# Cross-attention and feed-forward layer: the roundings of Q, K and the hidden chunks change engines

### What is the reference?

```python
x = x + xattn(layernorm(x), ctx, mask, Wq, bq, Wk, bk, Wv, bv, Wo, bo)   # softmax(q k^T / 4 + mask) v
x = x + ffn(layernorm(x), w1, b1, w2, b2)

def ffn(x, w1, b1, w2, b2):          # binarize(w) = mean|w| per row * sign(w)
    h = gelu(x @ binarize(w1).T + b1)
    return h @ binarize(w2).T + b2
```

### What does the change do?

For the next batch, VectorE makes the high part of Q and of every K piece itself, ahead of the low part, and ScalarE no longer takes part. In turn ScalarE makes the high part of each feed-forward chunk, in its own order directly behind that chunk's gelu, and VectorE only the low part. The wait for the previous stacks moves from ScalarE to VectorE with the high parts. The prologue and the second pass that a flag can ask for keep their form, but for a counter.

```diff
@@ ScalarE, iteration
                     exps(n, 4, 35)
-                    stacks_built(n)
-                    k_high(n + 1, 0, bank[0])
                     exps(n, 35, 41)
                 else:
                     exps(n, 0, 41)
-                if not last:
-                    if not first:
-                        stacks_built(n)
-                    q_high(n + 1, 0, bank[1])
                 exps(n, 41, 44)
                 if first:
-                    q_high(n + 1, 1, bank[1])
                     exps(n, 44, 46)
-                    k_high(n + 1, 1, bank[1])
                     exps(n, 46, 48)
-                    k_high(n + 1, 2, bank[1])
                     exps(n, 48, 64)
...
                     for c in range(CT):
                         split_y(p, c, half_slot(2, c))
-                    q_high(n + 1, 1, half_slot(0, 0))
-                    k_high(n + 1, 0, bank[1])
                     nc.scalar.activation(act_idle, zero[:], ACT.Gelu)
-                    gelu(p, 0)
-                    gelu(p, 1)
-                    k_high(n + 1, 1, bank[1])
-                    for m in range(2, HC):
+                    for m in range(HC):
                         gelu(p, m)
+                        high(p, m)
                     nc.scalar.activation(act_idle, zero[:], ACT.Exp)
                     exps(n, 44, 46)
-                    k_high(n + 1, 2, bank[1])
                     exps(n, 46, 64)
@@ VectorE
+            def stacks_built(b):
+                for g in range(NG):
+                    dve.wait_ge(stack_ready[g], stacked(g, b))
+
+            def q_both(b, t, src):
+                dve.wait_ge(q_ready, 2 * b + t + 1)
+                nc.vector.tensor_scalar(q_split[:, 0, t, :].bitcast(F32R), src, bq_s[:, t:t + 1], None, ALU.add
+                                        ).then_inc(q_hi, 1)
+                q_low(b, t, src)
...
             def low(b, m):
-                dve.wait_ge(hh_ready, HC * (b - (NB - 2)) + m + 1)
+                dve.wait_ge(hh_ready, HC * b + m + 1)
@@ VectorE, iteration
                 if first:
-                    k_low(n + 1, 0, bank[0])
+                    stacks_built(n)
+                    k_both(n + 1, 0, bank[0])
                 else:
                     take_o(p, 1, bank[0])
                 take_odd(n, 1)
                 if not first:
                     norm_y(p, 2 * p + (3 if last else 4))
                 if not last:
-                    q_low(n + 1, 0, bank[1])
+                    if not first:
+                        stacks_built(n)
+                    q_both(n + 1, 0, bank[1])
...
                 if first:
-                    q_low(n + 1, 1, bank[1])
+                    q_both(n + 1, 1, bank[1])
                 elif not last:
-                    q_low(n + 1, 1, half_slot(0, 0))
-                    k_low(n + 1, 0, bank[1])
+                    q_both(n + 1, 1, half_slot(0, 0))
+                    k_both(n + 1, 0, bank[1])
                 if not first and not last:
-                    split_h(p, 0)
-                    split_h(p, 1)
-                if not last:
-                    k_low(n + 1, 1, bank[1])
+                    low(p, 0)
+                    low(p, 1)
+                if not last:
+                    k_both(n + 1, 1, bank[1])
                 if not first and not last:
                     for m in range(2, HC):
-                        split_h(p, m)
+                        low(p, m)
                     output(p)
                 if not last:
-                    k_low(n + 1, 2, bank[1])
+                    k_both(n + 1, 2, bank[1])
```

More of the change, by code:

```diff
@@ L750, in k_high @@
                                      bias=bk_s[:, t:t + 1]).then_inc(k_hi, 1)
-            def stacks_built(b):
-                for g in range(NG):
-                    act.wait_ge(stack_ready[g], stacked(g, b))
             def exps(n, first, end):
@@ L1320, in _ @@
                 counted_loop(NB, EXACT_DONE, exact_batch)
-FAST_DONE, EXACT_DONE = 45, 39
+FAST_DONE, EXACT_DONE = 37, 39
 def _rows(w):
```

### What does the profiler show before the change?

One profiled execution on the slowest core, in us unless ns is written; L12 is line 12 of the kernel. 1 busy time (PEld: TensorE's weight loads), 2 busy tenths in 40 slices (PEclk: granted clock), 3 DMA queues, 4 the chain that ended last, 5 costly groups with the idle time before them and its releaser, 6 DMA issues.

```text
span 760.6 us, 16312 instructions
## 1 busy us (share of the span) xinstructions
PE 739.2 (97%) x5994; PEld 345.9 (45%) x5994; DVE 465.0 (61%) x936; ACT 597.1 (79%) x679; POOL 16.8 (2%) x21
## 2 busy tenths in 40 slices
PE   9899899999999999999999999999999999999995
PEld 6533233373334733346333653337433373333475
DVE  4551585458844687257863578645884468636875
ACT  3489688968898688985889778895889868899763
POOL 0000000000000000000000000000000000000000
PEclk9999999999999999999999999999999999999998
DMA  8994588335880378613894248923497037871001
GB/s 267 170 241 95 119 192 151 94 56 144 194 168 22 55 185 188 151 24 74 174 196 111 43 126 176 152 83 55 138 198 160 0 55 181 177 169 56 1 1 57
DMA packets 42193, 93.21 MB, mean 123 GB/s; under 512 B 10928, under 2 KB 23728, under 8 KB 38832
## 3 DMA queue, kind: packets, MB, share of 16 engines
q1 hardware_dynamic: 42032, 92.52, 54.1%
q10 hardware_dynamic: 128, 0.26, 0.3%
HBM read 38.21 MB, written 4.19 MB: 56 GB/s over the span
## 4 chain that ended last, share of the span: by engine, by line
issue 96%; PE 2%; DVE 1%; POOL 0%; ACT 0%; POOLq 0%; ACTq 0%
PE slot L380 1%; PE bank L391 1%; POOL rstd L281 0%; PE slot L391 0%; DVE ctx_s L916 0%; DVE x_parts L1043 0%; DVE ctx_s L1063 0%; DVE ctx_s L1074 0%; POOLq L283 0%; ACT hf L771 0%; DVE h_parts L1057 0%; ACT h_parts L778 0%; PE bank L336 0%; ACT x_parts L765 0%; POOLq L281 0%
## 5 line engine op out<-in xcount | busy, mean ns | idle before, releaser
L761 ACT ACTIVATE probs<-slot 128x1024 f32<-128x1024 f32 x512 | 484.2, 1031 | 60.6 <-PE slot L356 48.7
L367 PE MATMUL bank<-probs,v_aug 128*32 128x512 f32 x2048 | 244.1, 598 | 1.7 <-DVE k_split L947 1.6
L356 PE MATMUL slot<-q_stack,k_stack 64*128 64x512 f32 x1024 | 188.7, 448 | 7.5 <-ACT probs L761 5.2
L356 PEld LDWEIGHTS slot<-q_stack,k_stack 64*128 64x128 f32 x1024 | 82.4, 184 | 173.4 <-ACT probs L761 140.3
L367 PEld LDWEIGHTS bank<-probs,v_aug 128*32 128x32 f32 x2048 | 55.0, 109 | 117.1 <-issue 88.2
L771 ACT ACTIVATE hf<-slot,b_s,alpha 128x512 f32<-128x512 f32 x64 | 49.0, 775 | 34.3 <-DVE h_parts L1052 28.3
L380 PE MATMUL slot<-x_parts,w_sign 128*128 128x512 f32 x256 | 72.3, 414 | 0.7 <-DVE x_parts L1043 0.7
L320 PE MATMUL bank<-wv,ctx_s 128*32 128x256 f32 x1024 | 64.8, 389 | 0.0
L391 PEld LDWEIGHTS slot<-w_sign,h_parts 128*128 128x128 f32 x448 | 58.5, 188 | 6.2 <-DVE h_parts L1052 2.2
L391 PE MATMUL slot<-w_sign,h_parts 128*128 128x256 f32 x448 | 61.2, 283 | 0.0
L311 PE MATMUL bank<-ctx_s,wk 128*32 128x512 f32 (+1 forms) x232 | 53.0, 596 | 1.6 <-DVE q_split L940 0.9
(11 more groups left out here) (125 smaller groups left out, 546.2 us busy)
## 6 DMA issues: line engine op xcount, KB each, us to landing
k_stack<-k_split SPq DMA_DIRECT2D x200, 128.0 KB, 4.3
q_stack<-q_split SPq DMA_DIRECT2D x252, 64.0 KB, 2.5
stage<-in_mask SPq DMA_DIRECT2D x16, 512.0 KB, 4.0
xnT<-in_mask SPq DMA_DIRECT2D x16, 512.0 KB, 5.4
ctx_s<-in_ctx_t SPq DMA_DIRECT2D x7, 1024.0 KB, 4.8
k_stack<-k_split SPq DMA_DIRECT2D x112, 64.0 KB, 2.3
xn<-in_x SPq DMA_DIRECT2D x9, 512.0 KB, 3.7
y<-in_x SPq DMA_DIRECT2D x7, 512.0 KB, 4.8
```

The source lines that it names most:

```text
L356: last = nc.tensor.matmul(slot[e % 3][:, a * S:(a + 1) * S], k_stack[ROWS * a:ROWS * (a + 1), p, kc * P:(kc + 1) * P], q_stack[ROWS * a:RO ...
L367: last = nc.tensor.matmul(bank[g % 2][32 * h:32 * h + 32, :], v_aug[:, kc, g % 2, (g // 2) * GH + h, :], probs[:, e % 8, (h % 2) * S:(h % ...
L761: nc.scalar.activation(probs[:, e % 8, :], slot[e % 3][:], ACT.Exp, scale=SCALE).then_inc(exp_done, 1)
```

### What were the times without the change?

| | |
|---|---|
| time, median of 3 runs | 762.72 us (761.48 to 763.42) |
| the profiled execution's own time | 762.36 us |
| its span | 760.6 us |
| TensorE (PE) busy | 739.2 us, 97% |
| ScalarE (ACT) busy | 597.1 us, 79% |
| VectorE (DVE) busy | 465.0 us, 61% |
| granted TensorE clock, mean | 0.995 |

### Faster or slower?

Run time stayed within half a per cent, up by 0.26%.

| | before | after |
|---|---|---|
| time, median of 17 runs each | 762.58 us | 764.28 us |
| ratio, 95% interval | | 1.0026 (1.0015 to 1.0038) |
| span of the profiled execution | 760.6 us | 762.7 us |

The account below looks back on a forecast made before the run. The prediction took TensorE to bound the feed-forward loop. Six middle batches at 0.4 us made 2.4 us longer, less about 1 us back in the first batch: 764.0 us expected, range 759.0 to 767.5.

Parts of the forecast that it names:

- The main cause: End of the feed-forward stretch: chunk 6's copy delays the last gelu; TensorE waits about 0.3 us per middle batch.
- The loop is bound by TensorE: Middle chunks: ScalarE's slower copy eats about 0.2 us of 1.22 us slack, and TensorE still bounds the loop.
- The later Exp table costs nothing: After the last gelu: the later table costs nothing, since ScalarE idles 1.93 us a little further on.
- A term that was not there: Before the last K part: VectorE gains 0.75 us of work against 0.64 us idle, about 0.1 us more.
- 0.3 + 0.1 us: Per middle batch: about 0.3 us wait for the last gelu plus about 0.1 us from VectorE's added work.
- A term that was not shown: First batch: taking five K and Q parts out of ScalarE's exponentials gives back about 1 us, an estimate.
- The other side: First batch and stage ends: ScalarE's exponentials hold TensorE; 0.69 us returned at several places makes 758 us; over 0.3% faster 0.25.

### Why was the prediction right, and where it was not?

**The main cause, as forecast.** A middle batch, in which the feed-forward stretch of the batch before runs, became 0.37 us longer (0.38 by the rounded rows), and six of them make 2.2 us, where 1.1 to 2.9 us were measured. ScalarE works through its program in order, so the copy of chunk 6, which cannot start before TensorE frees its buffer, now stands ahead of the last gelu; the second of the two scores that follow overwrites that gelu's input, and TensorE waits for it. The prediction put the wait at about 0.3 us in each of six middle batches; the trace after has 0.32 us in the weight loads, and the multiplications of the two scores became 0.28 us longer (1.01 instead of 0.73 us). With chunk 6 alone given back to VectorE the wait is gone and the kernel takes 761.95 us, 0.9990 of the kernel before (0.9975 to 1.0005), where the whole change is at 1.0026. With only the chunk half of the change the kernel takes 764.57 us (1.0026) and shows the same 0.32 us; with only the Q and K half it takes 762.10 us (0.9990).

**The loop is bound by TensorE: right.** The prediction said that a slower split of the chunks would eat slack and no time. The low part is ready 1.03 us before its loads, against 1.22 us before, and TensorE's round of a chunk is 1.88 us. The same copy took 0.43 us on VectorE and 0.62 us on ScalarE. The Trainium skill, "Perfetto Trace Analysis", section "Optimizing Scalar/DVE Operations", says that where VectorE has one of its faster modes for an operation, it is the faster engine; the trace agrees on the faster engine, and does not show the mode.

**The later Exp table costs nothing: right.** The table load begins 2.03 us later (262.70 instead of 260.67), yet the exponentials after the first two still wait 0.85 us for TensorE. The Trainium skill, "ScalarE: Activation LUTs", section "What ACT_TABLE_LOAD costs", gives 1283 ns for the load and 2.66 us for a switch in all. The trace agrees with the first (1.28 us) and not with the second: from the start of the load (262.70) to the first exponential (264.10) are 1.40 us, with a small activation of 0.20 us among them, and the engine had no gap ahead of the load. The measurement decides.

**A term that was not there.** The prediction added about 0.1 us a batch because VectorE would come late to the last K piece, with 0.75 us more to do and 0.64 us of idle time there. That step failed. VectorE came to the piece 0.16 us after the loads of the scores (272.62, loads at 272.46) where it had been 0.14 us (272.08, loads at 271.94), and the part of the batch that holds this piece, from the matrix behind the chunks to the next transposes, did not become longer (0.01 us shorter). In its place stand two small terms that were not forecast. Of the 0.37 us, by TensorE's rows over five batches, 0.03 us come ahead of the chunks; they are there with the Q and K half alone and not with the chunk half alone. 0.27 us lie between the chunks' start and the loads behind the two scores, which is the main cause. The last 0.08 us lie in the last two chunks, whose sixteen loads lead to the next matrix 1.97 us later (262.44 to 264.41) instead of 1.88 us (262.01 to 263.89). There chunk 7's eight loads wait for its low part, which VectorE begins at 262.71 and ends 0.69 us later, at 263.40. The first of them starts at 263.46, 0.21 us after the load before it (263.25), where the other loads start 0.12 us apart (timeline of TensorE's loads from 263.45 us on):

```profile
263.46 1.02 PEld L391 LDWEIGHTS slot<-w_sign,h_parts 128*128 128x128 f32 x8
```

With the chunk half alone this is there too (1.97 us), with chunk 6 given back it is not (1.89 us). That 0.3 + 0.1 us met 0.37 us was therefore in part luck.

**A term that was not shown.** The 1 us that the prediction gave back for ScalarE's relief in the first batch was an estimate without a row. The six middle batches at 0.38 us make 2.3 us, and the medians differ by 1.7 us, which leaves room for some 0.6 us; but the interval, 1.1 to 2.9 us, holds 2.3 us as well. With the first batch put back on ScalarE and the rest as changed, the kernel took 764.99 us, 1.0035 of the kernel before (1.0016 to 1.0054): on the side of a gain from the first batch, but not apart from the whole change. The single traces show no gain of 1 us either: from the first transposes of the next batch's tokens (near 53 us) to the head of the first feed-forward stretch (near 151 us) it is 98.0 us in the kernel before and 98.5 us with the chunk half alone, where ScalarE makes these parts, and 98.8 us with the whole change, 97.8 us with chunk 6 given back and 98.1 us with the Q and K half alone, where VectorE does. So 764.0 us came close to the measured 764.28 us with the main term right in size, and with two lesser terms that are zero or open; that much of the closeness is luck.

**The other side, ScalarE's exponentials holding TensorE (758 us): wrong.** This price lay outside the forecast's own range of 759.0 to 767.5 us. The Q and K half alone takes just that work off ScalarE, and gave 0.9990 (0.9976 to 1.0004), far from 758 / 762.6 = 0.994.

### What carries over to other kernels?

When work moves to an engine that works in order, ask of each piece what it waits for, and what stands behind it in that order: a copy that is itself off the path held up the one instruction on the path, and TensorE stood 0.32 us a batch. The loop's middle hid the change and its last rounds did not: in the middle TensorE wants the finished chunk, and that had 1.03 us to spare; at the end the next scores want the buffer that the last gelu reads, and that gelu stood behind the copy. One exception in the last round (chunk 6 left where it was) took the loss away.

### What was not expected of the hardware?

Single executions of these kernels differ by microseconds in the first batch, where nothing of the feed-forward stretch runs. The wait for one stack of Q to land cost TensorE 0.82 us in the trace of the changed kernel and 3.66 us in that of the kernel that makes the first batch's parts on ScalarE again, while the five periods of the middle batches agree within 0.1 us in these two traces. A difference of 2 us was therefore better read from the period of the middle batches than from the spans of two traces.

The long wait also cost more than itself. Behind the 3.66 us TensorE worked for about 1.2 us (70.00 to 71.2) at a granted clock of 1.00; then the granted clock was 0.50, the lower of its two levels (1.2 GHz), from 71.2 to 74.4 us, and 1.00 again from 74.6 us on. Sixteen multiplications for Q took 2.83 us, most of it at the lower clock, and 1.92 us in the changed kernel, whose granted clock stayed at 1.00 from 67 to 75 us around and behind its wait of 0.82 us:

```profile
72.68 2.83 PE L303 MATMUL bank<-xnT,wq 128*32 128x512 f32 x16
```

```profile
69.56 1.92 PE L303 MATMUL bank<-xnT,wq 128*32 128x512 f32 x16
```

From the end of the wait (70.00 and 67.68) to the next use of the probabilities (76.35 and 72.56) are 6.35 us in the one trace and 4.88 us in the other, 1.5 us more, though TensorE stood in neither.
